# Attention and mixture-of-experts block on one core: key blocks read from PSUM, and a new order of the work on TensorE, ScalarE and VectorE inside a pipeline step

## The chip, the cores and the metric

The kernel runs on one core of a Trainium2 chip. The metric is the device time of one execution in microseconds; of the kernel before three executions were timed (327.79, 328.13 and 328.27, median 328.13). A further execution was profiled; the rows below are of that one.

The core's engines run apart and meet only at semaphores: TensorE (PE, matmuls and transposes), VectorE (DVE), ScalarE (ACT), GpSimd (POOL) and SyncE (SP, which issues most of the DMAs). Each engine works its own instructions strictly in program order: an instruction that waits for a semaphore holds back everything behind it on the same engine.

## The reference, cut to what matters

```python
x = x + xattn(layernorm(x), ctx, ctx)      # x: 64 x 64 x 256, ctx: 64 x 64 x 64
x = x + ffn(layernorm(x))

def xattn(q, k, v):                         # 16 query heads, 4 key/value heads, head size 16
    q = rope(rms_norm(q)); k = rope(rms_norm(k))
    scores = einsum('bgnqd,bgkd->bgnqk', q, k) / 4, causal mask
    return softmax(scores) @ v, heads joined, @ w_out.T

def ffn(x):                                 # 16 experts, 2 per token, capacity 128 each, plus a shared FFN
    scores = sqrt(softplus(x @ gate_w.T)); top 2 of scores + gate_b, weights normalised
    y = sum over the two experts of w * W2(silu(W1 x) * (W3 x)), tokens over capacity dropped
    return y + Ws2(silu(Ws1 x) * (Ws3 x))
```

The input is 4096 tokens of 256 numbers, so 32 tiles of 128 tokens (two sequences of 64 each).

## The kernel before

The first half, attention, is a software pipeline written out by hand. `pipeline` calls `body(t, p, i2)` on every engine for t = -2 to 39: steps -2 to 9 and 30 to 39 are written out, steps 10 to 29 are a hardware loop of two steps per pass (`p` is the parity of t). `active(t, lag)` says that in step t the engine does that stage's work for tile u = t - lag. What an engine does within a step is simply the order of the `if active(...)` blocks in its body; nothing else sorts it. The stages of a tile, with the step in which they run:

- VectorE `bn_stats` (t = u - 2), `bn_aggr`, variance and `negmean`; GpSimd raises the variance to the power -1/2 (`rstd`) and makes `shift`.
- ScalarE writes the normalised queries `XK` (lag -1, semaphore `xhat_done`); VectorE scales the keys into the same tile (`khat_done`) and multiplies the rope tables, `rp` twice (`roped`); GpSimd adds these in two halves into `QKR` (`summed`) and copies the keys a second time (`k_doubled`).
- TensorE transposes `QKR` into bank 0, `qk_ps`: two blocks of queries, one of keys (lag 0, `qk_transposed`). ScalarE copies it to `QT` (`q_copied`), and from there makes the bf16 `QA` in two instructions. VectorE spreads the keys into blocks, `KBD`; GpSimd masks these into `KA`. `QT`, `QA` and `KBD` each have two buffers, by parity.
- TensorE `row_maxima` for both halves of the heads (`KA` x `QA`, both lag 1, one early and one late in the step), each followed by a VectorE `tensor_reduce` into `MX` (`maxa`, `maxb`; one PSUM bank, `max_ps`, serves both).
- TensorE raw scores, `QT` x `KBD` (lag 2, `raw_scored`), 16 small matmuls into banks 2 to 5; a transpose of `MX` into `mixb`, a corner of bank 7; ScalarE copies it negated to `MM`; TensorE's `pick` matmuls add mask and minus maximum (`scored`); ScalarE's Exp writes `PT`.
- TensorE `PT` x values and x ones into `pv_ps` (lag 3); ScalarE `logsum`, `rsum`; VectorE `OT`; TensorE's output projection `OT` x `WO` into `mix_ps`, bank 7 (lag 4, `projected`); VectorE adds it to `X` (`x1_done`).
- From lag 5 on the second layernorm: `bn_stats`, `bn_aggr`, `rstd`; ScalarE `Z`; TensorE transposes Z into `mix_ps` (lag 8, `z_transposed`); ScalarE copies to `ZT`, the input of the shared FFN and of the router.

Two waits carry much below. ScalarE's copy to `QT` of tile t overwrites the buffer of tile t - 2, and so waits not only for its transposes but for `raw_scored` of tile t - 2, which TensorE computes in the same step t. And VectorE's `rp` in step t waits for `xhat_done` of tile t + 1, which ScalarE computes in the same step t.

From step 33 on TensorE has parts of the shared FFN ahead of its step; after the pipeline come the rest of the shared FFN, routing, and the 16 experts with gathers and scatters.

## Time and profile before

| | kernel before |
|---|---|
| median of three runs | 328.13 us |
| the profiled execution | 328.59 us, of it span 326.5 us |
| busy, whole span | PE 86%, DVE 74%, ACT 63%, POOL 61% |
| chain that ended last | PE 32%, DVE 29%, issue 14%, DMA 13%, POOL 4%, ACT 3% |
| attention pipeline | about 10 to 203 us |
| the two-step hardware loop (steps 10 to 29) | about 61 to 164 us |

The span is the time from the first to the last instruction; the device time of the same execution is 2.1 us longer. Busy shares over the whole span mix stages: in the pipeline's loop it is VectorE that is nearly always busy, behind it TensorE. The chain of waits goes back from the last instruction to what released it, and within the loop it runs over VectorE.

### The profile page before, as it was taken

How to read it: one execution, taken by the hardware profiler on the slowest of the kernel's cores; microseconds unless marked ns; L12 is line 12 of the kernel's file. 1: busy time of each engine (PE TensorE's matmuls, PEld its weight loads, DVE VectorE, ACT ScalarE, POOL GpSimd, SP SyncE). 2: the span in 40 equal slices, each digit the busy share in tenths (PEclk: the TensorE clock that was granted, in tenths of full speed). 3: DMA queues.
4: the chain of work that ended last, by engine and by line, in shares of the span. 5: the costliest groups of instructions: out<-in, count | busy, mean ns of one | idle time of the engine just before them, and what ended most of it. 6: DMA issues, size and time to landing. Idle time of an engine off the chain costs nothing.

```text
span 326.5 us, 9377 instructions
## 1 busy us (share of the span) xinstructions
PE 281.2 (86%) x2927; PEld 203.4 (62%) x2927; DVE 241.4 (74%) x692; ACT 205.5 (63%) x448; POOL 200.6 (61%) x285
## 2 busy tenths in 40 slices
PE   7377888898988889898898998999999989999940
PEld 6255665676766667666676653555556669999930
DVE  4778999999999999999996432769999156555530
ACT  2546678988889888898897546795544133333310
POOL 2679788766767667676773123435558568677661
PEclk9786999999999999999999999999999999999985
DMA  6970423422212222122222212596775929999542
GB/s 166 227 229 2 108 72 82 122 59 55 70 39 69 60 51 69 40 69 52 58 72 57 56 64 76 165 274 112 81 84 64 124 75 260 289 274 223 63 51 32
DMA packets 55097, 34.28 MB, mean 105 GB/s; under 512 B 30176, under 2 KB 52048, under 8 KB 55072
## 3 DMA queue, kind: packets, MB, share of 16 engines
q1 hardware_dynamic: 48736, 26.50, 30.3%
q0 software_dynamic: 6336, 7.47, 15.7%
q8 instruction: 13, 0.21, 0.3%
q14 instruction: 12, 0.10, 0.1%
HBM read 19.01 MB, written 14.94 MB: 104 GB/s over the span
## 4 chain that ended last, share of the span: by engine, by line
PE 32%; DVE 29%; issue 14%; DMA 13%; POOL 4%; ACT 3%; DVEq 3%; SPq 1%; POOLq 0%; ACTq 0%
PE PS L768 13%; DMA out<-YE,idx_out 10%; DVE MX L998 5%; DVE KBD L1083 4%; PE PS L839 4%; DVE rp L1070 4%; DVE stats L1019 3%; DVE X L1003 3%; PE PS L846 3%; DVE XK L1043 2%; PE PS L879 2%; PE PS L645 2%; PE PS L703 2%; DMA X<-x 1%; PE PS L730 1%
## 5 line engine op out<-in xcount | busy, mean ns | idle before, releaser
L408 POOL TENSOR_TENSOR rstd<-var_in,neghalf 128x2 f32<-128x2 f32 (+1 forms) x40 | 29.8, 745 | 62.8 <-DVE negmean L1062 47.1
L998 DVE TENSOR_REDUCE MX<-PS 128x8 bf16<-128x512 f32 x64 | 43.6, 682 | 2.2 <-PE PS L682 2.0
L768 PE MATMUL PS<-ZT,WS 128*112 128x512 f32 (+1 forms) x96 | 44.4, 600 | 0.0
L682 PE MATMUL PS<-KA,QA 128*128 128x256 bf16 x128 | 25.0, 277 | 22.4 <-DVE MX L998 11.7
L562 ACT ACTIVATE PT<-PS 128x1024 f32<-128x1024 f32 x32 | 32.8, 1025 | 8.9 <-PE PS L757 7.4
L420 POOL TENSOR_TENSOR QKR<-rp 128x160 f32<-128x160 f32 x64 | 37.5, 607 | 0.0
L745 PE MATMUL PS<-WO,OT 128*128 128x256 f32 x128 | 36.1, 405 | 0.5 <-issue 0.5
L391 POOL TENSOR_TENSOR KA<-KBD,pmask 64x512 bf16<-64x512 f32 x32 | 33.1, 1034 | 3.6 <-DVE KBD L1083 2.6
L476 POOL DMA_INDIRECT out<-YE,idx_out x16 | 25.2, 1573 | 11.4 <-DMA out<-YE,idx_out 4.3
L682 PEld LDWEIGHTS PS<-KA,QA 128*128 128x128 bf16 x128 | 9.8, 97 | 35.1 <-DVE MX L998 13.8
L1070 DVE TENSOR_TENSOR rp<-XK,turn 128x320 f32<-128x320 f32 x64 | 28.6, 488 | 0.6 <-ACT XK L512 0.5
L768 PEld LDWEIGHTS PS<-ZT,WS 128*112 128x112 f32 (+1 forms) x96 | 16.4, 181 | 19.1 <-issue 17.9
L544 ACT ACTIVATE QA<-QT 64x256 bf16<-64x256 f32 x64 | 26.6, 416 | 1.8
L730 PE MATMUL PS<-PT,VBD 128*32 128x128 f32 x512 | 27.4, 282 | 0.0
L745 PEld LDWEIGHTS PS<-WO,OT 128*128 128x128 f32 x128 | 21.7, 189 | 8.5 <-issue 6.9
L730 PE MATMUL PS<-PT,attc 128*32 128x128 f32 x512 | 26.7, 277 | 0.0
L924 PE MATMUL PS<-XE,W 128*112 128x128 f32 (+1 forms) x192 | 23.8, 274 | 0.0
L703 PE MATMUL PS<-QT,KBD 32*128 32x128 f32 x512 | 23.8, 301 | 0.0
L429 POOL TENSOR_TENSOR H<-GA,UA 112x512 f32<-112x512 f32 x7 | 10.1, 1446 | 22.2 <-ACT UA L572 22.2
L924 PEld LDWEIGHTS PS<-XE,W 128*112 128x112 f32 (+1 forms) x192 | 22.4, 182 | 0.4 <-issue 0.3
L703 PEld LDWEIGHTS PS<-QT,KBD 32*128 32x128 f32 x512 | 17.6, 189 | 7.0 <-issue 6.0
L512 ACT ACTIVATE XK<-X,shift,rstd 128x256 f32 (+1 forms) x32 | 19.1, 597 | 3.9 <-POOL shift L410 3.8
(189 smaller groups left out, 684.7 us busy)
## 6 DMA issues: line engine op xcount, KB each, us to landing
W<-w SPq DMA_DIRECT2D x16, 352.0 KB, 4.7
z_rows<-Z SPq DMA_DIRECT2D x32, 128.0 KB, 1.7
out<-X SPq DMA_DIRECT2D x32, 128.0 KB, 1.7
out<-ZT POOLq DMA_DIRECT2D x12, 256.0 KB, 5.7
X<-x SPq DMA_DIRECT2D x5, 512.0 KB, 6.6
VBD<-ctx SPq DMA_DIRECT2D x128, 8.0 KB, 2.0
W<-w SPq DMA_DIRECT2D x16, 112.0 KB, 4.8
X<-x SPq DMA_DIRECT2D x1, 1024.0 KB, 6.1
```

Of the source, the lines that this page charges most:

```text
L391: pool.tensor_tensor(KA[0:S, q, :, :].rearrange("p b (g k) -> p b g k", g=2), KBD[0:S, q, :, :].unsqueeze(2).to_broadcast([S, 2, 2, 2 * S] ...
L408: pool.tensor_tensor(rstd[:, q, lo:hi], var_in[:, q, lo:hi], neghalf[:, lo:hi], ALU.pow).then_inc(rstd_done, 1)
L420: pool.tensor_tensor(halves(QKR[:, q, 0:QK])[:, :, h, :], halves(rp[:, 0, :])[:, :, h, :], halves(rp[:, 1, :])[:, :, 1 - h, :], ALU.add).t ...
L562: act.activation(PT[:, q, :, :, :, :].rearrange("p n a b c -> p (n a) (b c)"), PS[:, 2:6, 0:2 * P], ACT.Exp).then_inc(probs_done, 1)
L682: last = pe.matmul(max_ps[:, b * 256:(b + 1) * 256], QA[:, q, nh, b, :], KA[:, q, b, :], start=True, stop=True)
L703: last = pe.matmul(sc_ps[blk][:, b * P:(b + 1) * P], KBD[rows, q, b, :], QT[rows, q, 0:NL, b * S:(b + 1) * S], start=(b == 0), stop=False, ...
L730: last = pe.matmul(pv_ps[r0:r0 + 32, col:col + P], w, PT[:, q, nh, gp, b, :], start=True, stop=True)
L745: last = pe.matmul(mix_ps[:, 0:D], OT[:, q, nl, :, :].rearrange("p a b -> p (a b)"), WO[:, nl, :], start=(nl == 0), stop=(nl == NL - 1))
L768: last = pe.matmul(B[bank][0:hi - lo, :], WS13[:, c, lo:hi], ZT[:, c, cols], start=(c == 0), stop=(c == 1))
L924: last = pe.matmul(ge_ps[q][0:hi - lo, k * P:(k + 1) * P], W13[:, r, c, lo:hi], XE[:, q, c, :], start=(c == 0), stop=(c == 1))
L998: dve.tensor_reduce(MX[:, q, nh * 8:(nh + 1) * 8], max_ps.rearrange("p (a k) -> p a k", k=S), AX.X, ALU.max).then_inc(done, 1)
L1070: dve.tensor_tensor(rp[:, v, :], XK[:, q, :], turn[:, v, :], ALU.mult).then_inc(roped, 1)
```

## The change

`KBD` is read straight from bank 0 in PSUM instead of from `QT`, which loses its third block, so ScalarE's copy is 128 x 256 instead of 128 x 384; the wait of that copy for `kbd_done` moves to TensorE's next transposes. Within a step, TensorE's projection moves from behind the `PT` matmuls to second place, right behind the transposes of `QKR`, and the transposes of Z move from second to late. ScalarE's step now begins with `QT` and `QA` and goes on with `XK`, `MM`, `Z`, `logsum`, `rsum`, `ZT`, `PT`. VectorE takes `bn_stats` first, `X` plus projection in the step of the projection itself (lag 4 instead of 5), and `rp` behind that addition and the first row maximum.

ScalarE, unrolled step 9, kernel before:

```order
L506 ACTIVATE ZT<-PS 128x2x128 [waits z_transposed]
L512 ACTIVATE XK<-X,shift,rstd 128x256 [waits roped,shift_done]
L521 ACTIVATE Z<-X,shift,rstd 128x256 [waits z_stored0,z_transposed,shift_done]
L530 ACTIVATE MM<-PS 16x128 [waits scored,max_transposed]
L537 ACTIVATE QT<-PS 128x384 [waits kbd_done,raw_scored,qk_transposed]
L544 ACTIVATE QA<-QT 64x256 [waits maxb_scored,q_copied]
L544 ACTIVATE QA<-QT 64x256
L553 ACTIVATE logsum<-PS 128x256 [waits pv_done]
L556 ACTIVATE rsum<-logsum 128x256 [waits ot_done,log_done]
L562 ACTIVATE PT<-PS 128x1024 [waits pv_done,scored]
```

The same step of the changed kernel:

```order
L506 ACTIVATE QT<-PS 128x256 [waits raw_scored,qk_transposed]
L513 ACTIVATE QA<-QT 64x256 [waits maxb_scored,q_copied]
L513 ACTIVATE QA<-QT 64x256
L521 ACTIVATE XK<-X,shift,rstd 128x256 [waits roped,shift_done]
L530 ACTIVATE MM<-PS 16x128 [waits scored,max_transposed]
L540 ACTIVATE Z<-X,shift,rstd 128x256 [waits z_stored0,z_transposed,shift_done]
L548 ACTIVATE logsum<-PS 128x256 [waits pv_done]
L551 ACTIVATE rsum<-logsum 128x256 [waits ot_done,log_done]
L557 ACTIVATE ZT<-PS 128x2x128 [waits z_transposed]
L563 ACTIVATE PT<-PS 128x1024 [waits pv_done,scored]
```

`XK` stood ahead of `MM` and `QT`; it now stands behind `QT` and both `QA`, and `QT` opens the step with its waits for the transposes and the raw scores. `ZT` has gone from the head of the step to its end.

TensorE from the start of step 9, kernel before:

```order
L666 MATMUL PS<-ident,QKR 128x128 [waits q_copied,summed]
L666 MATMUL PS<-ident,QKR 128x128
L668 MATMUL PS<-ident,QKR 128x128 [waits k_doubled]
L676 MATMUL PS<-ident,Z 128x128 [waits z_done,x1_done]
L676 MATMUL PS<-ident,Z 128x128
L682 MATMUL PS<-KA,QA 128x256 [waits maxb_done,qa_done,ka_done]
L682 MATMUL PS<-KA,QA 128x256
L703 MATMUL PS<-QT,KBD 128x128 [waits q_copied,probs_done]
L703 MATMUL PS<-QT,KBD 128x128 x7
L714 MATMUL PS<-identb,MX 16x128 [waits zt_done,maxb_done]
```

The same stretch of the changed kernel (L684 is the projection, L691 the row maxima, L713 the raw scores, L724 the transpose of `MX`):

```order
L668 MATMUL PS<-ident,QKR 128x128 [waits kbd_done,q_copied,summed]
L668 MATMUL PS<-ident,QKR 128x128
L670 MATMUL PS<-ident,QKR 128x128 [waits k_doubled]
L684 MATMUL PS<-WO,OT 128x256 [waits zt_done,x1_done,mm_done,ot_done]
L684 MATMUL PS<-WO,OT 128x256
L691 MATMUL PS<-KA,QA 128x256 [waits maxb_done,qa_done,ka_done]
L691 MATMUL PS<-KA,QA 128x256
L713 MATMUL PS<-QT,KBD 128x128 [waits kbd_done,q_copied,probs_done]
L713 MATMUL PS<-QT,KBD 128x128 x7
L724 MATMUL PS<-identb,MX 16x128 [waits x1_done,maxb_done]
```

Between the transposes of `QKR` and the row maxima there were two transposes of Z; there are now the two matmuls of the projection. The transpose of `MX` waits for `x1_done` where it waited for `zt_done`.

VectorE from the variance to the end of step 9, kernel before:

```order
L1057 TENSOR_SCALAR var_in<-mv 128x1 [waits aggr_done,shift_done]
L1060 TENSOR_SCALAR var_in<-mv 128x1 [waits z_aggr]
L1062 TENSOR_SCALAR negmean<-mv 128x2
L1070 TENSOR_TENSOR rp<-XK,turn 128x320 [waits summed,khat_done,xhat_done]
L1070 TENSOR_TENSOR rp<-XK,turn 128x320
L998 TENSOR_REDUCE MX<-PS 128x8 [waits max_transposed,maxa_scored]
L1083 TENSOR_TENSOR KBD<-QT,gmask 128x256 [waits ka_done,raw_scored,q_copied]
L1090 BN_STATS stats<-X 128x6 [waits x1_done]
```

The same stretch of the changed kernel:

```order
L1064 TENSOR_SCALAR negmean<-mv 128x2
L1069 TENSOR_TENSOR X<-X,PS 128x256 [waits projected]
L1005 TENSOR_REDUCE MX<-PS 128x8 [waits max_transposed,maxa_scored]
L1080 TENSOR_TENSOR rp<-XK,turn 128x320 [waits summed,khat_done,xhat_done]
L1080 TENSOR_TENSOR rp<-XK,turn 128x320
L1090 TENSOR_TENSOR KBD<-PS,gmask 128x256 [waits ka_done,raw_scored,q_copied]
L1097 BN_STATS stats<-X 128x6 [waits x1_done]
```

Behind `negmean` stood `rp`; there now stand the addition to `X` and a row maximum, and `rp` comes behind them. `KBD` reads PSUM.

The diff, cut to its core (where a block moved unchanged, one side of it is left out):

```diff
-        QT = keep(at, "QT", [P, 2, NL + 1, P], f32)
+        QT = keep(at, "QT", [P, 2, NL, P], f32)
...
 # ScalarE
-                if active(t, 8):
-                    u = t - 8
-                    act.wait_ge(z_transposed, u + 1)
...
+                if active(t, 0):
+                    u, q = t, p
+                    act.wait_ge(qk_transposed, u + 1)
+                    after(act, raw_scored, u - 1)
+                    act.activation(QT[:, q, :, :].rearrange("p a b -> p (a b)"), qk_ps[:, 0:NL * P], ACT.Copy).then_inc(q_copied, 1)
+
+                if active(t, 0):
+                    u, q = t, p
+                    act.wait_ge(q_copied, u + 1)
+                    after(act, maxb_scored, u - 1)
+                    for nh in range(NH):
+                        act.activation(QA[0:S, q, nh, :, :]...
...
-                    after(act, kbd_done, u - 1)
-                    act.activation(QT[:, q, :, :].rearrange("p a b -> p (a b)"), qk_ps[:, 0:3 * P], ACT.Copy).then_inc(q_copied, 1)
...
 # TensorE
                     after(pe, q_copied, u)
+                    after(pe, kbd_done, u)
                     for nl in range(NL):
                         pe.transpose(qk_ps[:, nl * P:(nl + 1) * P], QKR[:, q, nl * P:(nl + 1) * P], ident[:, :])
...
-                if (active(t, 8) or active(t, 2)) and active(t, 5):
-                    after(pe, x1_done, t - 4)
-                if active(t, 8):
-                    u, q = t - 8, p
-                    pe.wait_ge(z_done, u + 1)
...
+                if active(t, 4):
+                    u, q = t - 4, p
...
+                    pe.wait_ge(ot_done, u + 1)
+                    if active(t, 3):
+                        pe.wait_ge(mm_done, t - 2)
+                    if active(t, 9):
+                        pe.wait_ge(zt_done, t - 8)
+                    if active(t, 5):
+                        pe.wait_ge(x1_done, t - 4)
+                    for nl in range(NL):
+                        last = pe.matmul(mix_ps[:, 0:D], OT[:, q, nl, :, :].rearrange("p a b -> p (a b)"), WO[:, nl, :],
+                                         start=(nl == 0), stop=(nl == NL - 1))
+                    last.then_inc(projected, 1)
...
-                    if active(t, 8):
-                        pe.wait_ge(zt_done, t - 7)
+                    if active(t, 4):
+                        pe.wait_ge(x1_done, t - 3)
...
+                if active(t, 8):
+                    u, q = t - 8, p
+                    pe.wait_ge(z_done, u + 1)
+                    after(pe, zt_done, t - 8)
+                    if active(t, 4):
+                        pe.wait_ge(x1_done, t - 3)
                     if active(t, 2):
                         pe.wait_ge(mm_done, t - 1)
...
+                    for c in range(2):
+                        last = pe.transpose(mix_ps[:, c * P:(c + 1) * P], Z[:, q, c * P:(c + 1) * P], ident[:, :])
+                    last.then_inc(z_transposed, 1)
...
 # VectorE
-                if active(t, 5):
-                    u = t - 5
-                    dve.wait_ge(projected, u + 1)
+                if active(t, -2):
+                    x_loaded(dve, t, -2)
+                    dve.bn_stats(stats[:, q, 0, :], X[:, t + 2, :]).then_inc(stats_done, 1)
...
+                if active(t, 4):
+                    u = t - 4
+                    dve.wait_ge(projected, u + 1)
+                    dve.tensor_tensor(X[:, u, :], X[:, u, :], mix_ps[:, 0:D], ALU.add).then_inc(x1_done, 1)
+
+                if active(t, 1):
+                    row_max(t - 1, q, 0, maxa_scored, maxa_done)
...
-                                      QT[:, p, NL, :].rearrange("p (b k) -> p b k", b=2).unsqueeze(2).to_broadcast([P, 2, 2, S]),
+                                      qk_ps[:, NL * P:3 * P].rearrange("p (b k) -> p b k", b=2).unsqueeze(2).to_broadcast([P, 2, 2, S]),
```

## Rows read from the trace of the kernel before

**Rows 1.** Stretches of the span: busy time (and count) per engine, PEclk, DMA share, GB/s.

```profile
20.07:26.90 6.83, 3.48 (x40) 2.33 (x37) 5.91 (x17) 2.33 (x7) 4.99 (x10) 0.96 0.32 89
26.90:33.70 6.80, 6.13 (x67) 4.33 (x65) 5.27 (x16) 4.59 (x9) 6.25 (x10) 0.54 0.02 4
66.18:164.01 97.83, 84.86 (x1335) 64.61 (x1330) 91.02 (x286) 86.33 (x191) 65.39 (x114) 1.00 0.22 58
```

**Rows 2.** Waits inside 66 to 165 us: total, times, longest.

```profile
DVE XK L1043 <- DVE stats L1019: 3.5, 19, 0.2
```

**Rows 3.** Timeline, VectorE, one loop step: start, duration, what.

```profile
112.51 0.89 DVE L1070 TENSOR_TENSOR rp<-XK,turn 128x320 f32<-128x320 f32 x2
113.32 0.68 DVE L998 TENSOR_REDUCE MX<-PS 128x8 bf16<-128x512 f32 x1
113.92 0.68 DVE L1083 TENSOR_TENSOR KBD<-QT,gmask 128x256 f32<-128x256 f32 x1
...
114.87 0.40 DVE L1003 TENSOR_TENSOR X<-X,PS 128x256 f32 x1
```

**Rows 4.** Timeline, VectorE and GpSimd, 17 to 21 us.

```profile
17.99 0.89 DVE L1070 TENSOR_TENSOR rp<-XK,turn 128x320 f32<-128x320 f32 x2
...
19.12 1.00 POOL L420 TENSOR_TENSOR QKR<-rp 128x160 f32<-128x160 f32 x2
20.20 0.29 POOL L423 TENSOR_TENSOR QKR<-QKR,unit 128x64 f32<-128x64 f32 x1
```

**Rows 5.** Timeline, TensorE, one loop step.

```profile
110.30 0.27 PE L668 MATMUL PS<-ident,QKR 128*128 128x128 f32 x1
110.41 0.38 PE L676 MATMUL PS<-ident,Z 128*128 128x128 f32 x2
111.45 0.38 PE L682 MATMUL PS<-KA,QA 128*128 128x256 bf16 x2 [0.66 <-DVE MX L998]
111.75 0.73 PE L703 MATMUL PS<-QT,KBD 32*128 32x128 f32 x16
...
113.44 1.13 PE L745 MATMUL PS<-WO,OT 128*128 128x256 f32 x4
114.41 0.38 PE L682 MATMUL PS<-KA,QA 128*128 128x256 bf16 x2
...
115.41 0.33 PE L668 MATMUL PS<-ident,QKR 128*128 128x128 f32 x1
```

**Rows 6.** Timeline, ScalarE, one loop step.

```profile
111.19 0.38 ACT L506 ACTIVATE ZT<-PS 128x256 f32 x1
111.46 0.60 ACT L512 ACTIVATE XK<-X,shift,rstd 128x256 f32 x1
...
112.96 0.49 ACT L537 ACTIVATE QT<-PS 128x384 f32<-128x384 f32 x1
113.49 0.86 ACT L544 ACTIVATE QA<-QT 64x256 bf16<-64x256 f32 x2
```

**Rows 7.** Timeline, GpSimd and VectorE, key blocks beside the rank factors.

```profile
115.06 0.29 POOL L423 TENSOR_TENSOR QKR<-QKR,unit 128x64 f32<-128x64 f32 x1
115.47 1.03 POOL L391 TENSOR_TENSOR KA<-KBD,pmask 64x512 bf16<-64x512 f32 x1
...
166.81 1.03 POOL L391 TENSOR_TENSOR KA<-KBD,pmask 64x512 bf16<-64x512 f32 x1
...
167.62 0.31 DVE L1043 TENSOR_TENSOR XK<-C,rk 128x64 f32<-128x64 f32 x1
```

**Rows 8.** Timeline, VectorE: rope products of steps 9, 29 and 30.

```profile
60.92 0.89 DVE L1070 TENSOR_TENSOR rp<-XK,turn 128x320 f32<-128x320 f32 x2
...
164.01 0.89 DVE L1070 TENSOR_TENSOR rp<-XK,turn 128x320 f32<-128x320 f32 x2
...
168.59 0.89 DVE L1070 TENSOR_TENSOR rp<-XK,turn 128x320 f32<-128x320 f32 x2 [0.25 <-ACT XK L512]
```

**Rows 9.** Chain of waits: start, duration, what.

```profile
20.59 0.70 DVE MX L998
...
183.30 0.66 PE PS L703 x16
```

More of the change, by code:

```diff
@@ L500, in body @@
             def body(t, p, i2):
[L502 to L506 removed]
+                if active(t, 0):
[8 more added lines that the diff above has]
+                    for nh in range(NH):
+                        act.activation(QA[0:S, q, nh, :, :].rearrange("p b (nl s) -> p b nl s", nl=NL),
+                                       QT[nh * S:(nh + 1) * S, q, 0:NL, :].rearrange("p nl (b s) -> p b nl s", b=2),
+                                       ACT.Copy).then_inc(qa_done, 1)
                 if active(t, -1):
@@ L512, in body @@
                     act.activation(XK[:, q, 0:D], X[:, u, :], ACT.Identity, bias=shift[:, p, 0:1], scale=rstd[:, p, 0:1]).then_inc(xhat_done, 1)
+                if isinstance(t, int) and t == -1:
+                    constants()
+                if active(t, 2):
+                    u, q = t - 2, p
+                    act.wait_ge(max_transposed, u + 1)
+                    after(act, scored, u - 1)
+                    act.activation(MM[S:S + 16, q, :], mixb[0:16, :], ACT.Copy, scale=-1.0).then_inc(mm_done, 1)
                 if active(t, 7):
@@ L556, in body @@
                     act.activation(rsum[:, :], logsum[:, :], ACT.Exp, scale=-1.0).then_inc(rsum_done, 1)
+                if active(t, 8):
+                    u = t - 8
+                    act.wait_ge(z_transposed, u + 1)
+                    zt = ZT[:, :, bass.ds(u * P, P)] if not isinstance(u, int) else ZT[:, :, u * P:(u + 1) * P]
+                    act.activation(zt, mix_ps[:, 0:2 * P].rearrange("p (a b) -> p a b", a=2), ACT.Copy).then_inc(zt_done, 1)
                 if active(t, 2):
@@ L668, in body @@
                     pe.transpose(qk_ps[:, 2 * P:3 * P], QKR[:, q, D:QK + KV], ident[:, :]).then_inc(qk_transposed, 1)
-                if (active(t, 8) or active(t, 2)) and active(t, 5):
-                    after(pe, x1_done, t - 4)
-                if active(t, 8):
-                    u, q = t - 8, p
-                    pe.wait_ge(z_done, u + 1)
-                    for c in range(2):
-                        last = pe.transpose(mix_ps[:, c * P:(c + 1) * P], Z[:, q, c * P:(c + 1) * P], ident[:, :])
-                    last.then_inc(z_transposed, 1)
+                if active(t, 4):
+                    u, q = t - 4, p
+                    if isinstance(t, int) and u == 0:
+                        pe.wait_ge(wout_in, 16)
+                    pe.wait_ge(ot_done, u + 1)
[9 more added lines that the diff above has]
+                    last.then_inc(projected, 1)
                 def row_maxima(nh, scored_sem):
@@ L731, in body @@
                     last.then_inc(pv_done, 1)
-                if active(t, 4):
-                    u, q = t - 4, p
-                    if isinstance(t, int) and u == 0:
-                        pe.wait_ge(wout_in, 16)
-                    pe.wait_ge(ot_done, u + 1)
+                if active(t, 8):
+                    u, q = t - 8, p
[3 more added lines that the diff above has]
+                        pe.wait_ge(x1_done, t - 3)
                     if active(t, 2):
                         pe.wait_ge(mm_done, t - 1)
-                    if active(t, 8):
-                        pe.wait_ge(zt_done, t - 7)
-                    if active(t, 5):
-                        pe.wait_ge(x1_done, t - 4)
-                    for nl in range(NL):
-                        last = pe.matmul(mix_ps[:, 0:D], OT[:, q, nl, :, :].rearrange("p a b -> p (a b)"), WO[:, nl, :],
-                                         start=(nl == 0), stop=(nl == NL - 1))
-                    last.then_inc(projected, 1)
+                    for c in range(2):
+                        last = pe.transpose(mix_ps[:, c * P:(c + 1) * P], Z[:, q, c * P:(c + 1) * P], ident[:, :])
+                    last.then_inc(z_transposed, 1)
                 if active(t, 1):
@@ L1015, in body @@
                     row_max(t - 2, p, 1, maxb_scored, maxb_done)
-                if active(t, -2):
-                    x_loaded(dve, t, -2)
-                    dve.bn_stats(stats[:, q, 0, :], X[:, t + 2, :]).then_inc(stats_done, 1)
                 if not rolled and t in RK_AT:
```

27 lines of the change are left out of this document (2 added, 25 removed).

## The prediction

> **What bounds the kernel now.** I read the busy shares by stretch first, then the waits inside the pipeline's loop, then one loop step of each engine in time. In the stretch from 66.18 to 164.01 us, which is 19 steps, VectorE is busy 91.02 of 97.83 us, ScalarE 86.33, TensorE 84.86, GpSimd 65.39 [rows 1]. So a step takes 5.15 us, and VectorE works 4.79 us of it. Its largest idle is a wait for its own `bn_stats`, 3.5 us in 19 times [rows 2], and the timeline shows its instructions following each other without a gap [rows 3]. TensorE, ScalarE and GpSimd wait for it. The steps before and after the loop can be read from the starts of `rp`: 17.99 us (step 1), 60.92 (step 9), 164.01 (step 29), 168.59 (step 30) [rows 4, 8], and the last raw scores stand at 183.30 [rows 9]. Behind that TensorE is busy nearly throughout.
>
> **The change part by part, VectorE.** `KBD` takes 0.68 us [rows 3]; a two-operand instruction of the same 256 columns with one operand in PSUM, the addition to `X`, takes 0.40 [rows 3]. That bounds the new `KBD` between 0.40 and 0.68; I take 0.41, the like row, so 0.27 less. `bn_stats` no longer stands straight ahead of what waits for it, so up to 0.18 a step goes [rows 2]. By VectorE alone a step would come to about 4.7 us (5.15 - 0.27 - 0.18). This is a gain only if VectorE still sets the step.
>
> **The order of waits.** What I find against it is a ring that closes once a step. `rp` of step t needs `XK` of step t from ScalarE. In the kernel before, `XK` stands ahead of `QT` and is ready early: the only visible wait of `rp` for it in these rows is 0.25 us, in step 30 [rows 8]. In the changed kernel `XK` stands behind `QT` and both `QA`. `QT` waits for the raw scores of the same step (its buffer is theirs). The raw scores stand behind the row maxima, the projection and the transposes of `QKR` on TensorE. Those need GpSimd's `QKR`, and that needs `rp` of step t - 1. I go round once, from the start of one `rp` to the next:
>
> - `rp` twice, 0.89 [rows 3], and on to GpSimd: in the early step 0.24 lie between (18.88 to 19.12) [rows 4], while elsewhere hand-overs between engines take a few hundredths; I take 0.10. 0.99.
> - `QKR` in two halves up to the start of the copy of the keys, 1.08 (19.12 to 20.20) [rows 4]. It shrinks no further, since in that step nothing stands beside it. 2.07.
> - The copy, 0.29, and 0.06 to TensorE (115.35 to 115.41) [rows 5, 7]. 2.42.
> - The last transpose to the next matmul 0.11 (110.30 to 110.41) [rows 5]. 2.53.
> - The projection, which now lies here: 0.97 to the start of what follows (113.44 to 114.41) [rows 5]. 3.50.
> - The row maxima 0.30 (111.45 to 111.75), then the raw scores 0.73 [rows 5]. 4.53.
> - To ScalarE 0.05. `QT` in its new form is a copy of 256 columns from PSUM, as `ZT` is: 0.38 [rows 6]; its old form, 0.49, is the other bound. From its end to `QA` 0.04 (113.45 to 113.49) [rows 6]. 5.00.
> - `QA` twice 0.86 and 0.02 on, `XK` 0.60 [rows 6], 0.03 to VectorE. 6.51.
>
> The key blocks run beside this: `KA` starts 0.41 behind the start of the copy in one of the loop's two steps and takes 1.03 [rows 7], so with the hand-over it lets the row maxima go 1.49 behind that start, against 1.43 for the way over the projection. That adds 0.06 in every second step. 
>
> Everything else fits inside. ScalarE's other work (`MM` to `PT`) is some 3 us and has 4 between `XK` and the next `QT`. VectorE can add to `X` when the projection ends, 2.53 + 1.13 = 3.7 after `rp` [rows 5]; with its small instructions ahead and the addition and row maximum behind it is through at about 5, and then waits some 1.5 us for `XK`, so the 0.27 and the 0.18 above buy nothing, and the extra work of steps 1 to 7 (squares of the keys) is hidden as well. `XK` on VectorE may fall beside `KA`: at 167.62 it began while `KA` ran until 167.84 and took 0.31 until 167.93 [rows 7]. In the changed kernel it begins within `KA` in every step and should end just behind it, up to 0.6 us later than alone. That too is covered.
>
> **The sum.** Loop, 20 steps: 20 x 6.6 = 132, against 103.1 (60.92 to 164.01): +28.9. Steps 2 to 9: before 42.9 (17.99 to 60.92), now 8 x 6.5 = 52, and 1.5 more since in some of the early steps the clock is at 1.2 GHz, as it is from 26.90 to 33.70 [rows 1]: +10.6. `rp` of step 1 now stands behind the first row maximum, which starts at 20.59 [rows 9], so at about 21.2 instead of 17.99: +3.2. Step 30: 6.5 against 4.58: +1.9. From there to the last raw scores there were 14.7 us (168.59 to 183.30). Now `QT` of tile 31 comes 4.6 after `rp`, `KBD` and `KA` 1.9 more, then row maxima, raw scores, `PT` matmuls, picks, an FFN part of 1.8 and the projection: 12.3. That is -2.4. Together +42.2. The profiled execution took 328.59, its own sum so gives 370.8; the median of the runs is 0.46 below it, so 370.3, and I say 370.
>
> **Rivals.**
> *VectorE still sets the end, faster.* If `QT` could start right behind the transposes, ScalarE would have `XK` ready some 1.8 us sooner and the ring would be broken; then the slowest way is `rp`, `QKR`, copy, `KA`, VectorE's `XK` held up by it, the addition, row maximum: 2.07, then 0.33 (the mean of 0.25 and 0.41) and 1.03 for `KA`, then 0.5 as an estimate for the five small instructions and 0.34 + 0.60 for addition and row maximum, is about 4.9. 28 steps at 0.25 less, with a little lost at the start, make about 323. For it speaks that VectorE is what bounds now [rows 1]. Against it speaks the wait for the raw scores, which is in the order. It decides once at least 1.4 of the 6.5 us of the ring overlap. By the Trainium skill (SBUF — State Buffer, Who interferes with whom) an instruction of VectorE with at most one operand in SBUF does not contend with GpSimd; by that rule alone this change would be a gain of 0.27 a step on VectorE, and rows 3 agree with it in size. *Chance 0.05.*
>
> *Part of the ring overlaps.* If TensorE takes the row maxima and raw scores more tightly than the rows of before show, or hand-overs that I count twice are one, a step takes 5.9 to 6.0. Then 28 steps at 0.65 less: about 352. Nothing in the rows speaks for it, except that each term is read from another place. *Chance 0.12.*
>
> *The clock falls in the loop.* TensorE keeps its 4.47 us of work a step (84.86 in 19), now in 6.6: 68%, in pieces with gaps of 1 us and more. Between 20.07 and 26.90 it was busy 3.48 of 6.83, 51%, and the following 6.8 us ran at 1.2 GHz (granted 0.54 over the stretch, with its edges); at 87% in the loop it stayed at 2.4 GHz [rows 1]. 68% lies between. At 1.2 GHz the ring grows by about 0.1 + 1.0 + 0.2 + 0.5 = 1.8 (the terms of TensorE doubled where the array bounds them), to 8.4; TensorE is then busy nearly throughout and should win the clock back. With half the stretches at each level a step takes about 7.3, 0.7 more in 27 steps: 389. The Trainium skill says (TensorE: Matmul & The Clock Gate, What's actually happening) that "the default state is throttled, and activity releases the throttle", which is the direction of this rival. *Chance 0.25.*
>
> **How the numbers follow.** The ring as worked out 0.57, and the rest 0.01 for other things. Its own range is 364 to 377: with the loop's registers at nothing and no time at the low clock at the start it is 367, with `QT` at 0.49 and the hand-over to GpSimd at 0.24 a step takes 0.25 more, 377. The range for 8 in 10 goes from the middle of the partial overlap to beyond the clock's: 352 to 391. What can be told from no change is about 0.2%, 0.7 us; only the first rival ends faster. Faster 0.05, same 0.01, slower 0.94.
>
> **What would show it.** The loop's `rp` starts 6.6 us apart. VectorE waits for ScalarE's `XK` ahead of `rp`, some 1.5 us a step; ScalarE's `QT` waits for the raw scores, over 1 us a step; the chain of waits goes over `rp`, `QKR`, the projection, raw scores, `QT`, `QA`, `XK`. `KBD` takes about 0.41. Wrong would be: no wait of VectorE for ScalarE; a `QT` that starts before the raw scores of its step end; steps of 5.2 us or less; or a granted clock below 1.00 in the loop.

## The result and the profile after: slower by 17%

The changed kernel took 382.9 us (median of 380.41, 381.95, 383.86 and 386.1), the kernel before 328.2 beside it: ratio 1.167, 95% interval 1.159 to 1.175. The profiled execution took 381.95 us, of it span 379.9, so 53.4 more span than before (326.5). I had forecast 370, and 352 to 391 as the range.

From the changed kernel's page: the span, the busy time per engine, the granted clock of TensorE in 40 slices of 9.5 us, the chain that ended last by engine, and three groups (busy, mean ns of one, idle time ahead of them and who ended it).

```profile
span 379.9 us, 9428 instructions
PE 295.4 (78%) x2927; PEld 208.6 (55%) x2927; DVE 246.8 (65%) x692; ACT 205.2 (54%) x448; POOL 192.8 (51%) x285
PEclk9855799999999999999999989999999999999995
PE 56%; POOL 11%; ACT 11%; issue 10%; DVE 6%; DMA 2%; ACTq 1%; DVEq 1%; SPq 1%; POOLq 0%
...
L420 POOL TENSOR_TENSOR QKR<-rp 128x160 f32<-128x160 f32 x64 | 32.2, 523 | 81.0 <-DVE rp L1080 81.0
L1080 DVE TENSOR_TENSOR rp<-XK,turn 128x320 f32<-128x320 f32 x64 | 28.6, 488 | 54.8 <-ACT XK L521 54.8
L506 ACT ACTIVATE QT<-PS 128x256 f32<-128x256 f32 x32 | 12.3, 384 | 77.3 <-PE PS L713 72.9
```

No engine is near the whole of its time any more: VectorE fell from 74% to 65% of the span, TensorE from 86% to 78%. The last three lines name a ring: GpSimd's `QKR` waits for `rp`, `rp` waits for ScalarE's `XK`, and ScalarE, which has to make `QT` ahead of `XK`, waits for the raw scores (L713). The waits inside 80 to 200 us (18 steps) say the same; columns are total, times, longest:

```profile
POOL QKR L420 <- DVE rp L1080: 47.7, 18, 4.0
ACT QT L506 <- PE PS L713: 35.3, 17, 2.1
DVE rp L1080 <- ACT XK L521: 33.4, 18, 2.2
```

Where VectorE's largest wait was 3.5 us in 19 steps, for itself [rows 2], it now waits 1.86 us a step for `XK`, and ScalarE 2.1 us a step for the raw scores.

The stretches by engine, after (start:end, length, busy time and count of PE, PEld, DVE, ACT, POOL, then PEclk, DMA share, GB/s) answer to [rows 1]:

```profile
20.40:44.30 23.90, 17.83 (x146) 10.75 (x148) 15.65 (x42) 8.99 (x19) 12.93 (x22) 0.52 0.18 49
75.30:78.70 3.40, 3.40 (x47) 2.40 (x49) 1.80 (x8) 0.44 (x2) 1.06 (x3) 0.65 0.22 50
90.00:215.00 125.00, 88.82 (x1315) 65.48 (x1313) 90.43 (x278) 82.88 (x183) 58.91 (x111) 1.00 0.17 43
```

In the loop VectorE is busy 90.43 of 125.00 us, 72%, where it was 93%; TensorE 71%, where it was 87%. The granted clock is 1.00 there. It is not 1.00 in the first two rows, to which I come back.

One turn of the ring as the chain of waits of the changed kernel has it (start, duration, what):

```profile
127.78 0.12 DVE rp L1080
...
128.75 1.01 POOL QKR L420 x2
...
129.80 0.44 PE PS L668 x2
130.24 0.26 PE PS L670
130.50 0.98 PE PS L684 x4
131.48 0.22 PE PS L691 x2
131.70 0.70 PE PS L713 x16
...
132.48 0.39 ACT QT L506
132.90 0.04 ACT QA L513
...
133.78 0.61 ACT XK L521
...
134.51 0.12 DVE rp L1080
```

These are the stations of the prediction in its order, and 6.73 us from one `rp` to the next. The `rp` starts over the whole pipeline give this account:

| part | before | after | more | forecast |
|---|---|---|---|---|
| `rp` of step 1 | 17.99 | 22.94 | 4.95 | 3.2 |
| steps 2 to 9 | 42.93 | 57.22 | 14.3 | 10.6 |
| loop, 20 steps | 103.1 | 135.9 | 32.8 | 28.9 |
| step 30 | 4.58 | 6.63 | 2.05 | 1.9 |
| the rest | | | -0.7 | -2.4 |
| sum | | | 53.4 | 42.2 |

"The rest" is what is left of 53.4. It holds the stretch from `rp` of step 30 (222.69) to the last raw scores (238.71): 16.0 us, where 14.7 were before and 12.3 forecast. Behind the last raw scores the changed kernel takes 2.0 less than the kernel before.

### The profile page after: what moved, and what is told of

The parts are those of the page before. It is cut to its first block, busy times and chain, and to the rows that moved or that the text cites. A ratio compares the mean times of both kernels' runs of the same rounds, so it can differ in the third digit from the quotient of the medians.

```text
span 379.9 us, 9428 instructions
## 1 busy us (share of the span) xinstructions
PE 295.4 (78%) x2927; PEld 208.6 (55%) x2927; DVE 246.8 (65%) x692; ACT 205.2 (54%) x448; POOL 192.8 (51%) x285
## 4 chain that ended last, share of the span: by engine, by line
PE 56%; POOL 11%; ACT 11%; issue 10%; DVE 6%; DMA 2%; ACTq 1%; DVEq 1%; SPq 1%; POOLq 0%
PE PS L774 11%; PE PS L684 9%; POOL QKR L420 9%; PE PS L713 6%; DVE rp L1080 5%; PE PS L931 5%; ACT XK L521 5%; PE PS L846 4%; PE PS L668 4%; ACT QT L506 3%; PE PS L691 2%; PE PS L853 2%; ACT QA L513 2%; PE PS L670 2%; PE PS L939 2%
## 5 line engine op out<-in xcount | busy, mean ns | idle before, releaser
L420 POOL TENSOR_TENSOR QKR<-rp 128x160 f32<-128x160 f32 x64 | 32.2, 523 | 81.0 <-DVE rp L1080 81.0
L506 ACT ACTIVATE QT<-PS 128x256 f32<-128x256 f32 x32 | 12.3, 384 | 77.3 <-PE PS L713 72.9
L408 POOL TENSOR_TENSOR rstd<-var_in,neghalf 128x2 f32<-128x2 f32 (+1 forms) x40 | 25.9, 648 | 42.5 <-DVE negmean L1064 42.4
L668 PE MATMUL PS<-ident,QKR 128*128 128x128 f32 x64 | 15.2, 323 | 30.9 <-POOL QKR L420 30.9
L684 PE MATMUL PS<-WO,OT 128*128 128x256 f32 x128 | 37.5, 419 | 0.9 <-DVE OT L1017 0.7
L752 PE MATMUL PS<-ident,Z 128*128 128x128 f32 x64 | 13.1, 287 | 31.4 <-ACT MM L530 30.2
L752 PEld LDWEIGHTS PS<-ident,Z 128*128 128x128 f32 x64 | 6.6, 140 | 40.2 <-issue 38.8
L691 PE MATMUL PS<-KA,QA 128*128 128x256 bf16 x128 | 26.7, 293 | 1.8 <-POOL KA L391 1.0
L668 PEld LDWEIGHTS PS<-ident,QKR 128*128 128x128 f32 x64 | 6.9, 151 | 37.1 <-POOL QKR L420 27.5
L684 PEld LDWEIGHTS PS<-WO,OT 128*128 128x128 f32 x128 | 23.5, 202 | 6.9 <-issue 3.4
L713 PE MATMUL PS<-QT,KBD 32*128 32x128 f32 x512 | 24.8, 311 | 0.0
```

Of the source, the lines that this page charges most:

```text
L420: pool.tensor_tensor(halves(QKR[:, q, 0:QK])[:, :, h, :], halves(rp[:, 0, :])[:, :, h, :], halves(rp[:, 1, :])[:, :, 1 - h, :], ALU.add).t ...
L668: pe.transpose(qk_ps[:, nl * P:(nl + 1) * P], QKR[:, q, nl * P:(nl + 1) * P], ident[:, :])
L684: last = pe.matmul(mix_ps[:, 0:D], OT[:, q, nl, :, :].rearrange("p a b -> p (a b)"), WO[:, nl, :], start=(nl == 0), stop=(nl == NL - 1))
L691: last = pe.matmul(max_ps[:, b * 256:(b + 1) * 256], QA[:, q, nh, b, :], KA[:, q, b, :], start=True, stop=True)
L713: last = pe.matmul(sc_ps[blk][:, b * P:(b + 1) * P], KBD[rows, q, b, :], QT[rows, q, 0:NL, b * S:(b + 1) * S], start=(b == 0), stop=False, ...
```

## Experiments

All ratios are against the kernel before, run beside them. Line numbers are those of each kernel's own text. Step lengths are differences between starts of `rp`.

**First question: is it the place of `XK`?** The edit, on the changed kernel, in ScalarE's body:

```diff
+                if active(t, -1):                                  # XK, first in the step
+                    ...
+                    act.activation(XK[:, q, 0:D], X[:, u, :], ACT.Identity, ...).then_inc(xhat_done, 1)
                 if active(t, 0):                                   # QT, then QA
 ...
-                if active(t, -1):                                  # XK, behind QA
```

> The changed kernel with one block moved: ScalarE's XK stands first in its step again, ahead of QT and QA. Ring theory: the ring over the projection, raw scores, QT, QA and XK is broken; what is left is about 4.9 to 5.1 us a step (rp, QKR, copy, KA, VectorE's XK behind it, addition, row maximum), so 322 to 332 us in all, and VectorE no longer waits for ScalarE. Rival (the projection ahead of the row maxima, or the TensorE clock, costs the time whatever ScalarE does): 365 us or more.

Measured: 345.66 us, ratio 1.052 (1.045 to 1.059). Of the 55 us that the change costs, 37 go when this one block is moved back. `QT` no longer stands between the raw scores and `rp`. But the step did not fall to what I expected: its lengths alternate, 5.49 and 5.98 us. The chain of this kernel shows why, over one step:

```profile
119.60 0.44 DVE OT L1017
...
120.09 1.12 PE PS L684 x4
121.21 0.22 PE PS L691 x2
121.43 0.70 PE PS L713 x16
...
122.21 0.39 ACT QT L512
...
123.51 0.27 ACT MM L530
...
123.80 0.60 ACT Z L540
...
124.70 0.43 ACT rsum L551
...
125.33 0.43 DVE OT L1017
```

There is a second ring of the same make, hidden behind the first: `OT` lets the projection go, which now stands ahead of the raw scores; these let `QT` go, and ScalarE comes to `rsum`, for which the next `OT` waits, only behind `QT`, `QA`, `MM` and `Z`. I had not seen it in the order of the change. The main cause is confirmed, my figure for what lies under it was too low by 13.7 us at its nearest end.

**Does the second ring hold?** The same kernel with `Z` of the second layernorm moved behind `rsum`:

```diff
-                if active(t, 7):                                   # Z, behind MM
-                    ...
                 ...                                                # logsum, rsum
+                if active(t, 7):
+                    u, q = t - 7, (p + 1) % 2
+                    ...
+                    act.activation(Z[:, q, :], X[:, u, :], ACT.Identity, ...).then_inc(z_done, 1)
```

> The changed kernel with XK first on ScalarE and Z moved behind rsum. The second ring, OT, projection, row maxima, raw scores, QT, QA, MM, Z, logsum, rsum, OT, loses Z's 0.5 us a step: 5.0 and 5.5 instead of 5.5 and 6.0, so about 333 us. Rival (that ring isn't what binds): 344 to 347 us.

Measured: 339.22 us, ratio 1.032 (1.029 to 1.035), between the two expectations; steps 5.47 and 5.49, so a mean of 0.25 less. `Z` takes 0.60, and less than half of that came back. Inside 80 to 180 us VectorE's wait for `rsum` went from 17.3 us in 17 times to 10.0 in 18, and the chain no longer goes over it. It closes over TensorE and ScalarE instead: projection, row maxima, raw scores, `QT`, `QA`, `MM`, the transposes of Z, `ZT`, and back to the projection, which waits for `ZT` because both use bank 7:

```profile
127.89 0.37 ACT ZT L557
...
128.50 1.10 PE PS L684 x4
```

The projection before this one stands at 123.01 in the chain, one step of 5.49 earlier. So moving `Z` shortened the ring over `rsum`, and one over `ZT` of nearly the same length took its place. This is read from the chain; no run took the wait for `ZT` away.

**Half way back.** `XK` between `QT` and `QA`, so that only the 0.88 us of `QA` leaves the first ring:

```diff
                     act.activation(QT[:, q, :, :]..., qk_ps[:, 0:NL * P], ACT.Copy).then_inc(q_copied, 1)
+                if active(t, -1):                                  # XK here
+                    ...
                 if active(t, 0):                                   # QA
 ...
-                if active(t, -1):
```

> The changed kernel with ScalarE's XK between QT and the two QA. The ring loses both QA, 0.88 us a step, to 5.9. The second ring (OT, projection, row maxima, raw scores, QT, QA, MM, Z, logsum, rsum, OT), which took 5.74 a step on the mean with XK first, now holds XK as well, 0.5 us more, 6.2 to 6.3. So the second ring binds: 357 to 362 us. Rival (one ring alone): 0.88 us less in 28 steps, 355 to 358 us at the highest; if QA were not in the ring at all, 380 us and more.

Measured: 360.74 us, ratio 1.097 (1.090 to 1.105), inside what I expected, but in part by luck. Steps are 5.89 and 6.26: their mean of 6.08 is 0.72 below 6.80, not the whole 0.88, and below the 6.2 to 6.3 that I had expected. Three steps early in the loop took 7.83 to 7.94 instead of 6.26, with a granted clock of 0.78 or 0.79 over each. That is 4.9 us, and without it the time would lie near 356, where the rival of one ring alone was priced. Nor does the chain behind these steps go over the ring that I had named. It goes over `XK`, `QA`, `MM`, `Z`, `logsum`, `rsum`, `OT`, a row maximum, VectorE's small instructions down to `negmean`, and GpSimd back to `XK`:

```profile
120.30 0.71 POOL rstd L408
```

`QT`, held by the raw scores, ends within 0.13 us of the start of `XK` in both steps of a pass, so the two ways lie side by side and this run does not tell them apart. What it shows is that most of `QA` was in the first ring.

**Is ScalarE's order enough by itself?** The kernel before, with `KBD` from PSUM and ScalarE's order of the changed kernel for `QT`, `QA`, `XK`, `MM`, `Z`; TensorE and VectorE keep their old order:

```diff
+                if active(t, 0):                                   # QT, then QA, right behind ZT
+                    act.wait_ge(qk_transposed, u + 1)
+                    after(act, raw_scored, u - 1)
+                    ...
                 if active(t, -1):                                  # XK
 ...
-                if active(t, 7):                                   # Z moves behind MM
-                if active(t, 0):                                   # QT, QA stood behind MM
```

> The kernel before with key blocks from PSUM and, of the new orders, only ScalarE's QT, QA, XK ahead of MM and Z (ZT still first; TensorE and VectorE as before, so the projection is late and no part of the ring). Ring theory with KA beside the projection: rp, QKR, copy of the keys 2.07; KA until 1.33 to 1.49 behind; row maxima, raw scores, QT, QA, XK 3.0; 6.4 to 6.6 us a step, so 370 to 385 us: this order on ScalarE alone is enough, and KA fills the projection's place. Rival (the ring needs the projection in it): 5.5 us a step, 335 to 345 us.

Measured: 381.87 us, ratio 1.164 (1.160 to 1.169). ScalarE's order alone costs as much as the whole change, with steps of 6.86 and 6.96, where I had expected 6.4 to 6.6. Waits inside 80 to 180 us:

```profile
DVE rp L1072 <- ACT XK L526: 28.6, 14, 2.1
...
ACT QT L512 <- PE PS L704: 17.3, 15, 1.2
PEld PS L682 <- DVE MX L1000: 15.4, 22, 0.9
```

The third line is not in the changed kernel: here the ring closes over VectorE's row maxima (`rp`, `MX`, `KBD`, `stats`, `X`, `OT`, `MX`, then TensorE's row maxima and raw scores), not over the projection. In every second step the chain takes another way from the row maximum to `XK`, over VectorE's small instructions and GpSimd's `rstd` and `shift`: `shift` ends at 124.25 and `QA` at 124.27, so the two are level. The time was hit, then, by a ring that is longer and partly other than the expected one; what it has in common with the changed kernel's is raw scores, `QT`, `QA`, `XK`, `rp`. What the run does not show is that the projection's new place matters.

**The projection's place.** The changed kernel with the projection behind the raw scores:

```diff
-                if active(t, 4):                                   # projection, second in the step
-                    ...
                 ...                                                # row maxima, raw scores, transpose of MX
+                if active(t, 4):
+                    ...
+                    last.then_inc(projected, 1)
```

> The changed kernel with the projection moved behind the raw scores of its step (ahead of the transpose of MX). The projection is 0.97 us of the ring. Ring theory with KA beside it: the row maxima then wait for GpSimd's KA, which is ready 1.33 to 1.49 us behind the start of the copy of the keys, where the way over the projection took 1.43; so a step loses at most 0.1 us and the time stays at 378 to 384 us, with TensorE now waiting for KA. Rival (the projection's place alone is the cost): 0.97 us a step less, about 355 us.

Measured: 385.02 us, ratio 1.173 (1.165 to 1.180), steps 6.49 and 6.58 to 6.92. That is 1 us above what I expected, and the experiment did not isolate what it was made for, as the chain shows:

```profile
122.80 1.04 POOL KA L391
...
124.05 0.39 PE PS L675 x2
124.44 0.66 PE PS L697 x16
125.10 1.07 PE PS L713 x4
...
126.64 0.50 DVE MX L1005
...
127.64 0.50 DVE rp L1080
```

L713 is here the projection, L697 the raw scores. `KA` comes in ahead of the row maxima, as expected, but the chain then goes on to the projection, to VectorE's addition and row maximum, and these stand ahead of `rp`. A third ring, over the row maximum, of the same length as the first. That `KA` and the projection lie side by side needed another test.

**`KA` beside the projection.** Three kernels that leave work out: the first computes only the first contraction half of each output projection; the second that, and `KA` for one of a tile's two sequences only; the third only the latter, with the whole projection. Edits on the changed kernel:

```diff
-                    for nl in range(NL):
+                    for nl in range(1):
                         last = pe.matmul(mix_ps[:, 0:D], OT[:, q, nl, :, :]..., WO[:, nl, :], ...)
...
-                    pool.tensor_tensor(KA[0:S, q, :, :]...,
+                    pool.tensor_tensor(KA[0:S, q, 0:1, :]...,
```

> The changed kernel with only the first of the projection's two contraction halves computed (the other half of the sum is left out), so that the projection takes 0.49 us instead of 0.97. If KA runs beside it and is ready at the same time: the row maxima wait for KA instead, a step loses 0.1 us at most, 379 to 383 us. Rival (the projection alone sets this part of the ring): 0.48 us a step less, about 369 us.

> As the one with half the projection, and GpSimd writes the KA of only one of the two sequences of a tile (the other stays zero), some 0.5 us instead of 1.03. With both ways shortened the ring loses 0.48 us a step in either theory: 367 to 371 us. If it stays above 378 us, something else holds the row maxima.

> The changed kernel with the whole projection and the KA of only one of the two sequences of a tile (the other stays zero). The way over the projection is still there, so at most the 0.06 us of every second step goes: 380 to 384 us in both theories; a fall to 375 us or below would mean that KA, not the projection, is in the ring.

| | median | ratio | written-out step | loop steps |
|---|---|---|---|---|
| changed kernel | 382.9 | 1.167 | 6.53 | 6.73 / 6.86 |
| half projection | 379.25 | 1.160 (1.152 to 1.168) | 6.50 | 6.58 / 6.86, three of 7.5 to 7.7 |
| half `KA` | 381.77 | 1.166 (1.159 to 1.173) | 6.53 | 6.73 / 6.84, one of 8.0 |
| both halves | 375.57 | 1.146 (1.139 to 1.153) | 6.10 | 6.30 / 6.43, seven of 7.5 to 7.7 |

Taking 0.45 us off the projection alone changes a written-out step by 0.03, since `KA` then comes in; in that kernel's chain the projection's place is taken by this row:

```profile
120.77 1.04 POOL KA L391
```

Taking half of `KA` alone changes next to nothing in these steps. Both together take 0.43 off the ring. So the two lie side by side, within 0.03 us in a written-out step; in the loop halving the projection gives nothing in one step of the pass (6.86) and 0.15 in the other (6.73 to 6.58), so there `KA` was ready 0.15 earlier. Either of them holds the row maxima: the reading of the ring is confirmed at the one place where it splits. In steps 2 and 3, where there is no projection yet, half of `KA` alone takes 0.42 off (7.50 to 7.08).

The time of the second of these kernels, with both halves, is 4.6 us above the nearest end of what I expected, and the stretches show where it went (one long step from `rp` to `rp`, then the loop):

```profile
102.26:109.86 7.60, 5.39 (x68) 3.96 (x68) 4.70 (x16) 4.55 (x11) 2.80 (x6) 0.78 0.15 39
...
90.00:215.00 125.00, 87.80 (x1229) 63.79 (x1230) 83.18 (x276) 82.96 (x182) 51.32 (x112) 0.90 0.17 45
```

In the long step the half projection took 1.09 us (at 105.14) where it takes 0.67 at 112.46, the row maxima behind it 0.63 instead of 0.38: TensorE ran at 1.2 GHz there. Every second or third loop step was like this, some 1.25 us longer each, seven in the loop and one in step 30: some 10 us, more than is missing.

**`KBD` from PSUM alone**, on the kernel before:

```diff
-                    after(act, kbd_done, u - 1)
-                    act.activation(QT..., qk_ps[:, 0:3 * P], ACT.Copy).then_inc(q_copied, 1)
+                    act.activation(QT..., qk_ps[:, 0:NL * P], ACT.Copy).then_inc(q_copied, 1)
...
+                    after(pe, kbd_done, u)                         # ahead of the transposes of QKR
...
-                                      QT[:, p, NL, :]...
+                                      qk_ps[:, NL * P:3 * P]...
```

> The kernel before with only the key blocks read from PSUM (QT two blocks wide, the wait for kbd_done on TensorE). If VectorE sets the step and contention with GpSimd was what made KBD take 0.68 us: KBD 0.41, a step 4.9 instead of 5.15 us, so about 7 us less in 28 steps, 320 to 323 us. Rival (another ring is right behind VectorE, as the steps of 4.8 us from 168 us on hint, or KBD stays at 0.68): 325 to 328 us.

Measured: 325.64 us, ratio 0.992 (0.989 to 0.995). `KBD` takes 0.42 us instead of 0.68, but a loop step only 0.10 less (5.06 against 5.16), not 0.26: the rival's price. The waits inside 80 to 160 us name what comes next:

```profile
PEld PS L682 <- DVE MX L1000: 7.6, 8, 1.0
PEld PS L682 <- POOL KA L391: 6.9, 8, 0.9
```

TensorE's row maxima wait for VectorE's row maximum in half the steps and for `KA` in the others, and the chain goes over GpSimd's `rstd`, `QKR` and `KA`, TensorE and the projection. VectorE had bounded the kernel by a margin of 0.10 only.

**With `bn_stats` first on VectorE** (added to the last kernel; the block of `active(t, -2)` moves ahead of the addition to `X`):

```diff
+                if active(t, -2):
+                    x_loaded(dve, t, -2)
+                    dve.bn_stats(stats[:, q, 0, :], X[:, t + 2, :]).then_inc(stats_done, 1)
                 if active(t, 5):                                   # X plus projection
 ...
-                if active(t, -2):                                  # stood behind the row maximum
```

> The kernel before with key blocks from PSUM and VectorE's bn_stats first in its step, orders else as before. If the ring that binds now runs over VectorE's instructions between the projection and negmean (addition, OT, row maximum, bn_stats and its wait), then 0.34 and 0.26 us leave it: a step of 4.8 instead of 5.05, 317 to 321 us. Rival (bn_stats only moves within a VectorE that is busy all the time): 323 to 326 us.

Measured: 322.9 us, ratio 0.983 (0.981 to 0.986); steps 4.94 and 4.99. That lies 1.9 above my range (317 to 321) and at the edge of the rival's (323 to 326).

**And VectorE's wait for itself moved** (added to that one: in the loop the wait for `x1_done`, its own addition, stands ahead of the row maximum instead of ahead of `OT`):

```diff
                     after(dve, projected, u - 1)
-                    if rolled:
-                        dve.wait_ge(x1_done, t - 4)
                     dve.tensor_tensor(OT..., ...)
...
                 if active(t, 2):
+                    if rolled:
+                        dve.wait_ge(x1_done, t - 4)
                     row_max(t - 2, p, 1, maxb_scored, maxb_done)
```

> As the one with bn_stats first, and in the loop VectorE's wait for its own addition to X stands ahead of the row maximum instead of ahead of OT. If this wait (some 0.16 us between addition and OT) lies on what binds: 2 to 4 us less than with bn_stats first alone. Rival: within 0.5 us of it.

Measured: 320.15 us, ratio 0.974 (0.971 to 0.977), steps 4.72 and 4.90. It is 2.75 us less than the kernel it builds on, as expected, and the fastest of all. Of the change it keeps `KBD` from PSUM and `bn_stats` first; it moves one wait that the change had left in place, and leaves ScalarE's and TensorE's order as it was.

**The clock in the early steps.** The changed kernel with four idle matmuls of the identity ahead of the transposes of `QKR` in steps 2 to 9, in bank 0, whose contents the transposes overwrite:

```diff
+                    if isinstance(t, int) and 2 <= t <= 9:
+                        after(pe, q_copied, u)
+                        after(pe, kbd_done, u)
+                        for _ in range(4):
+                            pe.matmul(qk_ps[:, 0:P], ident[:, :], ident[:, :], start=True, stop=True)
                     pe.wait_ge(summed, (u + 1) * 2)
```

> The changed kernel with four matmuls of the identity put into TensorE's idle time ahead of the transposes of QKR in steps 2 to 9 (extra work, their result is overwritten). If the excess of steps 2, 3, 4 and 9 (7.5, 7.5, 8.05 and 8.03 us against 6.53) is the 1.2 GHz clock after idle stretches: the granted clock stays at 1.0 in more of these steps and the time falls by 2 to 5 us, to 378 to 381 us. Rival (those steps are long for waits of their own): no gain, or up to 2 us more for the added matmuls.

Measured: 381.07 us, ratio 1.159 (1.152 to 1.167), which overlaps the changed kernel's own interval: as a whole, unclear. Inside the profile it is plainer. From `rp` of step 0 to that of step 5 it takes 34.75 us instead of 36.45, each step at 2.4 GHz takes 0.10 more (6.63), and a low stretch turns up in step 10 (`rp` at 78.74 and 87.12), which lasts 8.38 with a granted clock of 0.80 over it.

The low stretches moved; that the early ones are avoidable it does not show.

## Why the prediction was right in its mechanism, and where its sum was short

*The ring.* Right. Both waits that were named are there (1.86 and 2.1 us a step, forecast some 1.5 and over 1), and the chain goes over the stations in their order. Moving `XK` ahead of `QT` takes two thirds of the loss away; moving it ahead of `QA` only takes 0.72 a step; putting only ScalarE's order into the kernel before brings the whole loss. A written-out step was forecast at 6.51 and takes 6.53, but that close a hit is luck: two misses of 0.2 cancel in it, as the table below shows. The time of 382.9 lies 6 above the 364 to 377 that the prediction gave the ring by itself; it is within 352 to 391 because that range reaches to the rival of the clock.

*The loop's waits.* The term that was mis-sized most: forecast 6.6 a step, measured 6.795, which makes +3.9 over 20 steps. Set against the turn of the ring shown above (6.73 us) and against a written-out one (from `rp` at 59.06), the forecast terms stand like this:

| from `rp` to | forecast | written out | loop |
|---|---|---|---|
| the last transpose | 2.42 | 2.47 | 2.46 |
| the projection | 2.53 | 2.73 | 2.72 |
| the row maxima | 3.50 | 3.60 | 3.70 |
| the end of the raw scores | 4.53 | 4.52 | 4.62 |
| `QT` | 4.58 | 4.60 | 4.70 |
| `QA` | 5.00 | 5.02 | 5.12 |
| `XK` | 5.88 | 5.90 | 6.00 |
| `rp` | 6.51 | 6.54 | 6.73 |

Four lines of the written-out turn, from the chain of waits:

```profile
61.53 0.26 PE PS L670
61.79 0.87 PE PS L684 x4
62.66 0.22 PE PS L691 x2
...
65.60 0.07 DVE rp L1080
```

Written out, the ring loses 0.20 against the forecast up to the projection, most of it between the last transpose and the projection (0.26 where I had 0.11). It wins back 0.10 in the projection (0.87, not 0.97) and 0.11 in the row maxima and raw scores (0.92, not 1.03). What the loop adds stands in other places: 0.11 between the start of the projection and the row maxima, and 0.09 ahead of `rp`. In the other step of the pass (`rp` at 120.91) 0.23 instead of 0.04 lies between the end of `QKR` and the first transpose, the row maxima start at 3.89 and the next `rp` at 6.87. I had allowed 0.05 to 0.15 in the loop for the ring as a whole, from VectorE's idle time at a wait for itself; it is 0.20 and 0.33. The loop's waits compare with values in registers, which the prediction gave as the reason. No run took such waits away, and the four ahead of the projection add nothing to its start in the step of the table (2.72 against 2.73), so the reason stays open.

*Steps 2 to 9.* I had 8 x 6.5 + 1.5. The steps at 2.4 GHz were right; the time at the low level was not. The granted clock is at the 1.2 GHz level from 20.4 to 44.3 us with no break (0.52 over the stretch, with its edges), where before it was 0.96 from 20.07 to 26.90 and 0.54 only behind that [rows 1], and steps 2 to 4 take 7.50, 7.51 and 8.05. A further 3.4 us at that level fall into step 9 (8.03), here in TensorE's timeline:

```profile
74.80 1.98 PE L684 MATMUL PS<-WO,OT 128*128 128x256 f32 x4
```

The projection takes 1.98 where it takes 1.04 in the steps before, and the raw scores 0.96 instead of 0.73. The four steps together cost 5.0 us above 6.53, where 1.5 stood: +3.5.

*`rp` of step 1.* Forecast behind the first row maximum, and it is (22.33, then 22.94). But I took the row maximum's start from the kernel before, 20.59 [rows 9], while in the new order `rp` of step 0 already waits 2.90 us for `XK`, and the row maximum behind it 3.05 us for TensorE. +1.75.

*The end of the pipeline.* -2.4 forecast, -0.7 measured, and here the forecast had the path wrong, not only a size. To the last raw scores it was 12.3 forecast and 16.0 measured, 3.7 more. `rp` of step 30 falls right ahead of a third stretch at the low level, 225.4 to 228.8, in which the projection took 1.94 us, so `QT` comes 5.9 behind `rp` instead of 4.6. From there I had gone over `KBD` and `KA`, 1.9 to the row maxima. The chain goes over `QA`, `MM`, `Z`, `rsum`, `OT` and the projection, the second ring of the experiments, and takes 4.55:

```profile
231.55 0.43 DVE OT L1017
232.04 1.11 PE PS L684 x4
```

Behind the last raw scores 2.0 come back that were not in the sum, 1.1 ahead of the router and 0.9 with the experts; why is open. So the term is off by +1.7.

Together 3.9 + 3.5 + 0.2 + 1.75 + 0.15 + 1.7 = 11.2, and 370.8 + 11.2 is the profiled execution's 381.95 within the rounding. The 0.2 are the eight early steps at 6.53 instead of 6.5, the 0.15 is step 30.

*The rivals.* "The clock falls in the loop" (389) did not come true as worked out: in the loop behind step 9 the clock is 1.00 with TensorE 71% busy. Yet its mechanism gave some 5 us of the 11, in single stretches around the loop, and in the kernel with both halves it held within the loop. It should not have been a rival that excludes the ring but a surcharge on it. "Part of the ring overlaps" (352) is refuted in size by the table of stations: the projection, row maxima and raw scores are 0.2 tighter than forecast in a written-out step, where this rival needed 0.5 to 0.6 in all, and the stations ahead of them lose as much. "VectorE still sets the end" (323) is refuted by its wait for `XK`; its arithmetic was too kind as well, since in the order of before, without that ring, the gain of `KBD` from PSUM was 0.10 a step, not 0.25.

*The small terms.* `KBD` takes 0.42 (forecast 0.41). The Trainium skill (SBUF — State Buffer, Who interferes with whom) says that an instruction of VectorE with at most one input in SBUF does not contend with GpSimd; the trace agrees with it on this instruction, 0.42 with one input in PSUM where it took 0.68 with both in SBUF. `XK` on VectorE, which reads and writes SBUF, falls beside `KA` and takes 0.69 to 0.85 us in the loop instead of 0.23, ending some hundredths behind it, as forecast:

```profile
130.08 1.03 POOL L391 TENSOR_TENSOR KA<-KBD,pmask 64x512 bf16<-64x512 f32 x1
...
130.50 0.69 DVE L1045 TENSOR_TENSOR XK<-C,rk 128x64 f32 x1
```

It is hidden, as forecast: VectorE waits for ScalarE's `XK` behind it.

## What to carry to other kernels

When engines run a software pipeline with a fixed order each, follow every engine's new first wait back to where it comes from: if the way comes back to the same instruction of the step before, the step is at least as long as that way, whatever the busy shares say. Then look for the next ring of nearly the same length before promising what undoing the first will bring; here a second stood at 5.5 to 6.0 us behind the first at 6.8, and others at 6.5 to 7.0 in two other orders. A time that comes out as expected does not show that the expected ring sets it; two of these runs hit their time over another way, so read the chain too. And a cheaper instruction on the busiest engine brings only the margin to the next way (0.10 of 0.26 us here), so measure it alone before reordering for it.

## What the hardware showed that I had not expected

The same step takes longer in the hardware loop than written out: 6.73 and 6.86 us against 6.53. In the chain the difference shows as `issue` and as small pieces of the engines' own queues, a few hundredths each, and as a longer way from the projection to the row maxima. That register-valued waits are the reason is argued, not shown.

Behind the first steps the low clock came in single stretches: 3.4 us twice in the changed kernel, in each of which TensorE was busy throughout (3.40 of 3.40 us). Over 125 us of loop, a TensorE busy 71% of the time kept 1.00 in the changed kernel, 68% gave 0.97 with half the projection, and 70% gave 0.90 with both halves. With `XK` ahead of `QA` 79% gave 0.96 from 68.57 to 184 us. The busy share does not order these. What does stays open.
